# First group's fields turned on the chip, dense features' sums ahead of the groups, top layers half by half

### What is the reference?

```python
e = jnp.stack([tbl_0[ids[:, 0]], ..., tbl_31[ids[:, 31]]], axis=1)   # (1024, 32 fields, 32 width)
# interaction layer, W = filter_0 (32*32, 128), then filter_1 (32*128, 128); prev starts as e
z = jnp.einsum('bhd,bmd->bhmd', x0, prev).reshape(b, h * m, d)
cur = jax.nn.relu(jnp.einsum('bpd,pn->bnd', z, W[0])); outs.append(cur); prev = cur
result = jnp.sum(jnp.concatenate(outs, axis=1), axis=-1)             # (1024, 256)
h = jnp.concatenate([result, dense_ctx], axis=1)                     # (1024, 272)
h = jnp.maximum(h @ W_top1 + b_top1, 0.0)                            # 512
h = jnp.maximum(h @ W_top2 + b_top2, 0.0)                            # 256
y = h @ W_top3
```

### What does the change do?

Group 0's blocks are no longer stored and loaded: its fields are laid out twice over, six copies shared by ScalarE and VectorE lay out the repeated and the five moved blocks, and TensorE turns them into PSUM, from which the pairs are multiplied. Group 1's stores and loads come first on the queue, and two of its loads are issued by ScalarE; its pairs are made behind steps 2 and 3 of group 0 instead of 0 and 2. The dense features are turned and multiplied by their rows of W_top1 once 27 gathers are issued; the sums, with the bias, stay in SBUF until VectorE adds them in layer 1. The top layers run first half, then second half, on banks in the order in which the last group leaves them, and the third fold of the pooled maps moves from behind the last group to its step 4.

```diff
-HALF_FOLD_AFTER = [0, 1]
-HALF_TURN_AFTER, HALF_COPY_AFTER = 6, 7
+HALF_FOLD_AFTER = [0, 1, 4]
+HALF_TURN_AFTER, HALF_COPY_AFTER = 1, 2
+
+
+FIRST_PAIRS_AFTER = FIRST_REPEAT_AFTER = [2, 3]
+DENSE_WANTED = 26
...
+        startup = scaled[:, 1, :, :].rearrange("p a c -> p (a c)")
+        dense_t = startup[:, 0:BATCH]
+
+        moved = startup[:, BATCH:BATCH + (BLOCKS + 1) * COLS].rearrange("p (n c) -> p n c", c=COLS)
+        dense_hidden = [filter1_full[:, (o + 1) * BATCH:(o + 2) * BATCH] for o in range(HID1 // P - 1)]
+        dense_hidden.append(dense_in[:, :, :].rearrange("p t f -> p (t f)"))
...
-        mlp_steps = [(half, layer, o) for layer, outs in ((1, HID1), (2, HID2)) for half in range(2)
+        mlp_steps = [(half, layer, o) for half in range(2) for layer, outs in ((1, HID1), (2, HID2))
                      for o in range(outs // P)]
+        dense_steps = [(half, o) for half in range(2) for o in range(HID1 // P)]
+        DENSE_STEPS = len(dense_steps)
+
+        mlp_banks = [2, 3, 0, 1, 4, 5]
...
+        def move_fields(engine_copy, n):
+
+            first, step = (DIST * (n - 1), 1) if 0 < n <= FULL else (DIST * FULL if n else 0, 0)
+            at = twice[:, :, first:first + 1]
+            window = bass.AP(tensor=at.tensor, offset=at.offset,
+                             ap=[at.ap[0], [2 * FIELDS, TILES], [step, DIST], [1, FIELDS]])
+            return engine_copy(moved[:, n, :].rearrange("p (j k f) -> p j k f", j=TILES, k=DIST), window)
...
-            for bt, f in rows[:FIELDS + AHEAD]:
+            for n, (bt, f) in enumerate(rows[:FIELDS + AHEAD]):
                 gather(bt, f)
+                if n == DENSE_WANTED:
+                    nc.gpsimd.memset(early_t[0:1, 0:1], 0.0).then_inc(dense_wanted, 1)
...
+            early_can_be_taken(1)
+            act.wait_ge(dense_wanted, 1)
+            take_early(1)
+            nc.scalar.activation(twice[:, :, 0:FIELDS], rows_of(0), ACT.Copy).then_inc(twice_ready, 1)
+            act.wait_ge(twice_ready, 2)
+            move_fields(copy, 0).then_inc(moved_by_act, 1)
+            take_turned(1)
+            for n in (2, 4):
+                move_fields(copy, n).then_inc(moved_by_act, 1)
+            act.wait_ge(first_turned, 1)
+            nc.scalar.activation(repeated[:, 0, :], inner[0][:, :], ACT.Copy).then_inc(first_repeated, 1)
             take_fields(0, 0)
-            take_turned(0)
-            early_can_be_taken(1)
-            take_early(1)
-            take_turned(1)
+            act.wait_ge(turned_stored, 32)
+            for t in FIRST_BY_ACT:
+                act.dma_start(pairs[:, 1, t, :], rows_of_pair(1, DIST * t, 1, DIST)).then_inc(moved_loaded[1][t], 16)
...
+                if layer == 1:
+                    act.wait_ge(hidden_added, layer1_through(n))
+                    nc.scalar.activation(hidden1[:, o, cols], hidden1[:, o, cols], ACT.Relu).then_inc(hidden_ready, 1)
+                else:
+                    act.wait_ge(hidden_summed, n + 1)
+                    nc.scalar.activation(hidden2[:, o, cols], inner[mlp_banks[n % RING]][:, :],
+                                         ACT.Relu, bias=bias2[:, o:o + 1]).then_inc(hidden_ready, 1)
+                if half == 0 and n == steps_through(0, 1) - 1:
+                    copy_half(1)
+                if (half, layer, o) == (1, 1, 0):
+                    take_y(0)
+            take_y(1)
...
+            def take_dense():
+                for half, bank in ((0, maps_sum), (1, spread)):
+                    dve.wait_ge(dense_turned, half + 1)
+                    nc.vector.tensor_copy(dense_t[:, half * 512:(half + 1) * 512],
+                                          bank[:, :]).then_inc(dense_copied, 1)
+                for n, (half, o) in enumerate(dense_steps):
+                    dve.wait_ge(dense_summed, n + 1)
+                    nc.vector.tensor_scalar(out=dense_hidden[o][:, half * 512:(half + 1) * 512], in0=inner[n % RING][:, :],
+                                            scalar1=bias1[:, o:o + 1], scalar2=None,
+                                            op0=ALU.add).then_inc(dense_ready, 1)
...
             def first_pairs(t):
-                dve.wait_ge(repeated_loaded[0], 16)
-                dve.wait_ge(moved_loaded[0][t], 16)
-                nc.vector.tensor_tensor(pairs[:, 0, t, :], pairs[:, 0, t, :], repeated[:, 0, :],
+                if t == 0:
+                    dve.wait_ge(first_repeated, 1)
+                dve.wait_ge(first_turned, t + 2)
+                rows = slice(0, FIELDS) if t == FULL else slice(0, P)
+                nc.vector.tensor_tensor(pairs[rows, 0, t, :], inner[t + 1][rows, :], repeated[rows, 0, :],
                                         ALU.mult).then_inc(pairs_ready, 1)
...
+                        fold_pooled(*((0, 2), (2, 4), (4, 8))[n])
+                    makes = PAIRS_AFTER if positive(G) else FIRST_PAIRS_AFTER
...
+            take_dense()
+            dve.wait_ge(rows_gathered, 16 * FIELDS)
+            nc.vector.tensor_copy(twice[:, :, FIELDS:2 * FIELDS],
+                                  embedded[:, :, 0:TILES].rearrange("p f j -> p j f")).then_inc(twice_ready, 1)
+            dve.wait_ge(twice_ready, 2)
+            for n in (1, 3, 5):
+                move_fields(nc.vector.tensor_copy, n).then_inc(moved_by_dve, 1)
...
+            def add_dense(half):
+                for n, (h, layer, o) in enumerate(mlp_steps):
+                    if (h, layer) != (half, 1):
+                        continue
+                    dve.wait_ge(hidden_summed, n + 1)
+                    cols = slice(half * 512, (half + 1) * 512)
+                    nc.vector.tensor_tensor(hidden1[:, o, cols], inner[mlp_banks[n % RING]][:, :],
+                                            dense_hidden[o][:, cols], ALU.add).then_inc(hidden_added, 1)
+
+            add_dense(0)
             for j in range(TILES):
                 pool_total(GROUPS - 1, 1, j)
             pool_group(GROUPS - 1)
-            copy_turned(1)
+            add_dense(1)
...
+            def sum_y(half):
+                pe.wait_ge(hidden_ready, steps_through(half, 2))
+                for k in range(HID2 // P):
+                    last = nc.tensor.matmul(turned[1 - half][0:1, :], top3[:, k:k + 1],
+                                            hidden2[:, k, half * 512:(half + 1) * 512],
+                                            start=(k == 0), stop=(k == HID2 // P - 1))
+                last.then_inc(y_summed, 1)
+
+            def turn_dense():
+
+                pe.wait_ge(top_loaded, 16 * 8)
+                for half, bank in ((0, maps_sum), (1, spread)):
                     for j in range(TILES):
+                        last = nc.tensor.transpose(bank[:, j * P:(j + 1) * P], dense_in[:, half * TILES + j, :],
+                                                   identity[:, :])
+                    last.then_inc(dense_turned, 1)
+
+            def contract_dense():
+                for n, (half, o) in enumerate(dense_steps):
+                    pe.wait_ge(dense_copied, 2)
+                    if n >= RING:
+                        pe.wait_ge(dense_ready, n - RING + 1)
+                    nc.tensor.matmul(inner[n % RING][:, :], top1[:, 2, o * P:(o + 1) * P],
+                                     dense_t[:, half * 512:(half + 1) * 512], start=True,
+                                     stop=True).then_inc(dense_summed, 1)
+
+            def turn_first():
+
+                pe.wait_ge(dense_ready, DENSE_STEPS)
+                for n in range(BLOCKS + 1):
+                    pe.wait_ge((moved_by_act, moved_by_dve)[n % 2], n // 2 + 1)
+                    for j in range(TILES):
+                        last = nc.tensor.transpose(inner[n][:, j * P:(j + 1) * P], moved[:, n, j * P:(j + 1) * P],
+                                                   identity[:, :])
+                    last.then_inc(first_turned, 1)
...
+            pe.wait_ge(dense_wanted, 1)
+            turn_dense()
+            contract_dense()
             turn_fields(1)
+            turn_first()
...
-            pe.wait_ge(chain_added, GROUPS * DUOS * V_ADDS)
-            pe.wait_ge(fill_scaled, GROUPS * TILES * S_FILLS)
             for n, (half, layer, o) in enumerate(mlp_steps):
                 cols = slice(half * 512, (half + 1) * 512)
-                if n >= RING:
+                bank = inner[mlp_banks[n % RING]]
+                if n == 0:
+                    pe.wait_ge(chain_added, GROUPS * DUOS * V_ADDS - 2 * UNIT_H)
+                    pe.wait_ge(pooled_folded, 3)
+                elif n == 2:
+                    pe.wait_ge(fill_scaled, GROUPS * TILES * S_FILLS)
+                elif n == 4:
+                    pe.wait_ge(chain_added, GROUPS * DUOS * V_ADDS)
+                elif n >= RING:
                     pe.wait_ge(hidden_ready, n - RING + 1)
...
                     terms = [(top1[:, k, o * P:(o + 1) * P], rhs[:, cols])
```

(144 more changed lines are left out.)

5 lines of the change are left out of this document (1 added, 4 removed).

### What does the profiler show before the change?

How to read it: one execution, slowest core, us unless ns; L and a number is a source line. 1 busy time by engine, 2 the same in 40 slices (tenths; PEclk the granted TensorE clock), 3 DMA queues, 4 the chain that set the end, 5 groups by cost and what they waited for, 6 DMA issues and landing times.

```text
span 1848.4 us, 34389 instructions
## 1 busy us (share of the span) xinstructions
PE 1774.3 (96%) x6952; PEld 1303.7 (71%) x6952; DVE 1458.5 (79%) x4692; ACT 1246.9 (67%) x4494; POOL 1404.1 (76%) x774
## 2 busy tenths in 40 slices
PE   0599999999999999999999999999999999999999
PEld 0377777777777777777777777777777777777763
DVE  2378888887887888888888888888888888888881
ACT  1266776776676677667767766776676777677662
POOL 7278787877877888787878778787878887676661
PEclk9999999999999999999999999999999999999999
DMA  3222112112211211221122122112111211111100
GB/s 95 75 63 61 52 58 68 55 51 65 65 49 57 68 53 52 65 64 51 56 68 55 51 64 66 50 56 67 58 51 61 67 50 55 62 58 47 58 1 0
DMA packets 78306, 104.86 MB, mean 57 GB/s; under 512 B 11960, under 2 KB 33976, under 8 KB 78281
## 3 DMA queue, kind: packets, MB, share of 16 engines
q1 hardware_dynamic: 70089, 100.40, 16.0%
q0 software_dynamic: 8192, 4.21, 2.5%
HBM read 96.18 MB, written 8.39 MB: 57 GB/s over the span
## 4 chain that ended last, share of the span: by engine, by line
PE 92%; POOL 3%; DMA 2%; issue 1%; DVE 1%; SPq 1%; ACT 0%; DVEq 0%; ACTq 0%; POOLq 0%
PE inner L616 25%; PE inner L617 25%; PE inner L618 25%; PE maps_sum L593 14%; PE inner L676 2%; POOL embedded L294 2%; POOL scaled L308 1%; DVE scaled L532 1%; DMA pairs<-wrapped_fields 1%; DMA wrapped_fields<-early_t 1%; SPq L269 0%; PE maps_sum L582 0%; ACT scaled L393 0%; DMA embedded<-in_tbl,ids_all 0%; SPq L270 0%
## 5 line engine op out<-in xcount | busy, mean ns | idle before, releaser
L393 ACT ACTIVATE scaled<-inner,fields 128x128 f32<-128x128 f32 x4096 | 1112.1, 383 | 444.9 <-PE inner L618 423.0
L532 DVE SCALAR_TENSOR_TENSOR scaled<-inner,fields,scaled 128x128 f32<-128x128 f32 x4096 | 1133.1, 345 | 277.9 <-PE inner L618 236.2
L308 POOL TENSOR_TENSOR scaled<-scaled 128x2048 f32<-128x2048 f32 (+2 forms) x384 | 1061.9, 2765 | 324.7 <-DVE scaled L532 289.2
L616 PE MATMUL inner<-filter_high,maps_low 128*128 128x512 f32 x2048 | 895.7, 437 | 5.1 <-DVE scaled L532 2.5
L617 PE MATMUL inner<-filter_low,maps_high 128*128 128x512 f32 x2048 | 812.9, 397 | 0.0
L618 PE MATMUL inner<-filter_high,maps_high 128*128 128x512 f32 x2048 | 812.3, 397 | 0.0
L616 PEld LDWEIGHTS inner<-filter_high,maps_low 128*128 128x128 f32 x2048 | 386.4, 189 | 142.9 <-issue 33.2
L617 PEld LDWEIGHTS inner<-filter_low,maps_high 128*128 128x128 f32 x2048 | 387.5, 189 | 127.4 <-issue 45.2
L618 PEld LDWEIGHTS inner<-filter_high,maps_high 128*128 128x128 f32 x2048 | 386.6, 189 | 93.8
L593 PE MATMUL maps_sum<-pairs,filter_sum 128*128 128x512 f32 x640 | 310.9, 600 | 12.5 <-DVE pairs L458 12.5
L294 POOL DMA_INDIRECT embedded<-in_tbl,ids_all x256 | 247.7, 968 | 71.6 <-issue 48.2
(11 more groups left out here) (40 smaller groups left out, 195.3 us busy)
## 6 DMA issues: line engine op xcount, KB each, us to landing
pairs<-wrapped_fields SPq DMA_DIRECT2D x256, 256.0 KB
repeated<-wrapped_fields SPq DMA_DIRECT2D x64, 256.0 KB
wrapped_fields<-early_t SPq DMA_DIRECT2D x128, 64.0 KB, 1.6
embedded<-in_tbl,ids_all POOLq DMA_INDIRECT x256
pairs<-wrapped_fields SPq DMA_DIRECT2D x64, 64.0 KB, 11.6
top<-in_W_top SPq DMA_DIRECT2D x2, 256.0 KB, 3.0
top<-in_W_top SPq DMA_DIRECT2D x1, 512.0 KB, 4.1
ids_all<-in_ids SPq DMA_DIRECT2D x1, 128.0 KB, 2.6
```

Of the source, the lines that this page charges most:

```text
L308: nc.gpsimd.tensor_tensor(tiles[:, :, 0:width], tiles[:, :, 0:width], tiles[:, :, width:2 * width], ALU.add).then_inc(folded, 1)
L393: last = nc.scalar.activation(scaled[:, duo, a, at:at + MAPS], s_banks[a][:, c * MAPS:(c + 1) * MAPS], ACT.Copy, scale=fields[:, par, j, i ...
L532: nc.vector.scalar_tensor_tensor(out=acc, in0=v_banks[step % 2 * 2 + a][:, c * MAPS:(c + 1) * MAPS], scalar=fields[:, par, duo * 2 + a, h: ...
L616: nc.tensor.matmul(y[:, :], low, filter1_high[:, cols], start=True, stop=False)
```

### What were the times without the change?

| | before |
|---|---|
| time, median of 3 runs | 1851.24 us (1848.92 to 1851.99) |
| profiled execution | 1850.16 us, span 1848.4 us |
| TensorE busy | 1774.3 us, 96% |
| VectorE, ScalarE, GpSimd busy | 79%, 67%, 76% |
| mean granted TensorE clock | 0.997 |

### What was expected?

TensorE was taken to set the time wherever it has work, so only the start and end could change: 1851.2 - 12 (start) - 7 (end) = 1832 us, range 1825 to 1841.

### What happened to the run time?

New time over old: 0.9905, so faster.

| | before | after |
|---|---|---|
| time, median | 1850.08 us (4 runs, 1847.27 to 1851.99) | 1832.02 us (4 runs, 1830.53 to 1833.95) |
| profiled execution | 1850.16 us, span 1848.4 us | 1833.95 us, span 1832.2 us |
| TensorE busy | 1774.3 us, 96% | 1773.4 us, 97% |
| VectorE, ScalarE, GpSimd busy | 79%, 67%, 76% | 80%, 68%, 77% |

The ratio is 0.9905, 95% interval 0.9893 to 0.9917: 18 us faster. TensorE is busy as long as before within 1 us, so the gain is idle time.

The account below looks back on a forecast made before the run.

Parts of the forecast that it names:

- The start's term: Ahead of the first fill: 10 us from an earlier first fill plus the 1.93 us stall removed, together minus 12 us.
- The end's term: Behind the last fill: earlier first products, higher clock, eight dense products gone, less fold delay and add/relu waits; minus 7 us.
- the 3.28 us gap: TensorE's gap at the end, followed by a low clock; its removal was to be worth 2.5 us more.
- the fold's delay: In the last group, where VectorE is nearly full: the 3.71 us fold makes the last step about 2 us later.
- The rival: Start at low clock, first fill near 73 us; end's waits lower the clock again; 1855 us, chance of slower 0.03.
- the waits for add and relu: In the top layers at the end: each half waits once, about 1.8 us, twice.

### Why was the prediction right, and where its terms were off?

The forecast was 1832 us, a gain of 19: 12 at the start and 7 at the end. Measured were 1832.0 us against 1850.1 before. The mechanism was right; that the total came out to the microsecond is luck, since it hides two terms that were off and a third that was not foreseen. The terms below are read from one profiled execution of each kernel, with two marks: VectorE's pairs for group 2 and for group 63.

**The main cause is the start.** With group 0's blocks sent through DRAM again, and all else of the change kept (the dense sums a little earlier), the kernel took 1846.5 us: 14.5 of the 18 us come from turning group 0's fields on the chip, and from group 1's loads, which then stand first on the queue. At group 2's pairs that kernel was 17.35 us behind the changed one. The reasoning was that TensorE is busy from the first fill on, so whatever brings the first fill forward comes off the end. The first fill was forecast at 64.5 us and came at 63.52, against 74.50 before; the dense sums were forecast to end near 53 us and ended at 53.9. That they stand on the path was right as well: with them left out, the first fill came at 60.4 us and the kernel took 1829.3 us; begun 6 us earlier, they gave 60.9 and 1828.1 us. Their price was 3.1 us and not the 4.65 by which they hold up the transposes of group 0's fields: with them just ahead, these 24 transposes ran at the high clock and took 2.81 us, and in both other kernels 4.32. In the kernel that begins them earlier the granted clock reads 0.50 there.

**The start's term was too small.** At group 2's pairs the changed kernel is 14.75 us ahead of the kernel before, not 12. The sum counted the earlier first fill and the end of the 1.93 us for which TensorE waited for VectorE in group 0, but left out that the fills themselves got faster: before, TensorE issued 8 instructions in the first 3.5 us of group 0, and 10 in the 4 us behind that wait, against 27 in 6 us between. After the change it comes out of 10 contraction instructions in 4.46 us and has no such stretch in group 0.

**The end's term was too large in the profiled execution, 4.5 instead of 7 us, and the step that was off is the clock.** The forecast was that the first top products, which no longer wait for the third fold or for VectorE's last step, would start about 1 us earlier (they do, by 1.55) and, without the 3.28 us gap ahead of them, at the high clock. The fold's move into step 4 brought the gap back in another place: TensorE waits 1.92 us for VectorE in the last step of fills, and the first 16 instructions of the top layers take 9.9 us instead of 7, at a granted clock of 0.50 at first. With the fold put behind the last group again the wait is gone, the first top layer runs at the high clock from its first instruction and starts 3.3 us earlier, and the kernel takes 1827.6 us; the forecast had put the fold's delay at about 2 us. Over the profiled executions of all kernels, it was 45.2 us from the first top product to the end before, 42.3 to 42.4 in the two where the clock fell behind that wait, and 39.5 to 39.6 in the three others. In those with the high clock and the fold still in step 4, the end's gain is 1.55 + 5.6 = 7.2 us, the size that was forecast. The fall is not in every execution of the changed kernel: the profiled one is the slowest of four, at a mean granted clock of 0.998, and the other three read 1.000, so the median owes it little. The Trainium skill, "TensorE: Matmul & The Clock Gate", section "HAM oscillation — how this bites in real kernels", describes work that starts on the low clock because of a wait ahead of it, of 3 to 5 us in its example; this trace agrees on the start, with 1.7 to 1.9 us for the first pairs and 0.86 us for the later ones, but here it followed a wait of only 1.92 us.

**The loop gave 3 us back, which was not foreseen.** From group 2's pairs to group 63's the profiled execution after took 1644.45 us, before 1641.43. Between most groups both keep 26.9 us; the difference comes mostly in every eighth group, two ahead of the next 128 samples. ScalarE's wait for their gathers is longer after the change. Waits over the whole span (engine line, waited for: us in total, times, longest), after, and below it before:

```profile
ACT scaled L449 <- DMA embedded<-in_tbl,ids_all: 5.9, 4, 1.7
```

```profile
ACT scaled L393 <- DMA embedded<-in_tbl,ids_all: 4.1, 4, 1.1
```

That wait does not explain the 3 us. The profiled executions of the four kernels with a part undone, left out or moved took 1.6 to 3.5 us longer than before in this stretch too, and the wait does not go with it: it was 2.3 us in the kernel through DRAM, which took 2.2 us longer than before, and 7.9 us in the kernel with the dense sums earlier, which took 1.6 longer. Whether the change causes the 3 us or the one profiled execution of before was a quick one stays open: no run isolated it.

**The rival**, that the dense products, transposes and contractions would all run at the low clock and make the kernel slower (1855 us), did not happen: of the 16 dense instructions only the first ones ran slowly (8.9 us in all), and the contractions ran at the high clock even with nothing on TensorE before the rows came. Nor did the waits for add and relu at the end bring the clock down: behind each of 1.54 us the next 16 instructions took 7.1 us. Two parts of it did come in smaller size, the low clock behind a wait at the end and, where the dense sums did not stand right ahead of them, in the transposes.

### What carries over to other kernels?

When one engine is busy from a first instruction to a last, count a change at the start to a fixed mark some groups later, not only to the first instruction: the clock of the first work and the stalls behind it belong to the same term. Work moved off the tail into a group in which the engine has no slack comes back as a wait of the engine that bounds the group; the better place is a wait of that engine behind the groups, as for the fold beside GpSimd's last additions (4.4 us here, of which 3.3 are the delay). Work put in front of the data's arrival delays what follows unless it ends before the data comes: begun 6 us earlier, the dense sums let the first fill start 2.65 us earlier. It is not all loss when it runs late, since it kept the clock up for the transposes behind it (1.5 us), so weigh the two.

### What did the runs show of the hardware that was not expected?

A wait of 1.9 us of TensorE in the last step of fills was followed by the low clock in two profiled executions (1.7 to 1.9 us for the first pairs of instructions) and by the high clock in two others (0.86 to 0.97 us), with the same code at the end of all four. It is worth 2.7 us of the time of an execution. Two waits did it too: behind 1.68 us and 0.73 us with one transpose between them, the 24 transposes of group 0's fields ran at a granted clock of 0.50 with the dense sums 6 us earlier, while behind a single 1.70 us in the changed kernel they ran at the high clock. The granted clock's record does not always show a low clock: it reads 1.00 in the first 3.5 us of fills of the kernel before, in which only 8 instructions were issued, against 27 in the 6 us behind them, and over the 4.32 us of transposes in the kernel without the dense sums, where the pace is that of the low clock.
